# Row 1's input turned by VectorE's 32x32 block transpose, and its layer 0 two steps later

**Profiler page.** The page is one execution under the profiler, slowest core; times in us unless marked ns, Lnnn a source line. Parts: engine busy times, 40 slices in busy tenths (PEclk is TensorE's granted clock), DMA queues, the critical chain, the costliest instruction groups (busy, mean ns, idle before and its releaser), DMA issues.

```text
span 64.8 us, 1076 instructions
## 1 busy us (share of the span) xinstructions
PE 60.7 (94%) x288; PEld 48.9 (75%) x288; DVE 48.1 (74%) x97; ACT 37.8 (58%) x74; POOL 28.9 (45%) x34
## 2 busy tenths in 40 slices
PE   5987999999999999999999999999999999999930
PEld 2316888888888888888888888888888888889920
DVE  0135376887699587399999979979899947898660
ACT  0283366699987973997779644466444853453000
POOL 4711459368758577877555950000007193004000
PEclk9999999999999999999999999999999999999999
DMA  0499999999779900000000000000000000000224
GB/s 0 83 276 365 241 357 337 334 301 290 98 254 379 314 26 0 0 10 0 0 0 0 0 0 0 0 0 0 10 0 0 0 0 0 0 0 0 81 95 147
DMA packets 8438, 6.48 MB, mean 100 GB/s; under 512 B 1265, under 2 KB 7026, under 8 KB 8434
## 3 DMA queue, kind: packets, MB, share of 16 engines
q1 hardware_dynamic: 7552, 5.51, 29.4%
q0 software_dynamic: 160, 0.52, 2.2%
q10 hardware_dynamic: 722, 0.40, 2.0%
HBM read 5.91 MB, written 0.52 MB: 99 GB/s over the span
## 4 chain that ended last, share of the span: by engine, by line
PE 85%; DMA 6%; DVE 4%; issue 1%; DVEq 0%
PE up_ps L680 9%; PE gate_ps L683 8%; PE up_ps L686 8%; PE up_ps L683 8%; PE gate_ps L680 8%; PE gate_ps L686 8%; PE acc_ps L697 7%; PE acc_ps L699 7%; PE acc_ps L696 7%; DMA b_nat<-in_L_cond_Bs 6%; DVE out_sb L548 2%; PE gate_ps L750 2%; DVE x2T L593 1%; PE up_ps L632 1%; PE gate_ps L612 1%; PE up_ps L731 1%
## 5 line engine op out<-in xcount | busy, mean ns | idle before, releaser
L303 POOL TENSOR_TENSOR w_lo<-w_raw,w_hi 128x512 fp32r<-128x512 f32 x15 | 19.4, 1293 | 10.9 <-ACT w_hi L377 7.8
L406 ACT ACTIVATE gelu_g<-gate_ps 128x512 f32<-128x512 f32 x24 | 14.3, 599 | 14.9 <-PE gate_ps L686 14.2
L542 DVE TENSOR_TENSOR h_lo<-up_ps,h_hi 128x512 fp32r<-128x512 f32 x23 | 15.7, 681 | 0.2
L534 DVE SCALAR_TENSOR_TENSOR up_ps<-up_ps,route_w,gelu_g 128x512 f32<-128x512 f32 x15 | 11.4, 757 | 5.5 <-PE up_ps L686 5.2
L399 ACT ACTIVATE h_hi<-up_ps 128x512 fp32r<-128x512 f32 x23 | 13.7, 595 | 0.6 <-DVE up_ps L532 0.6
L680 PE MATMUL up_ps<-x_hi,w_hi 128*128 128x512 f32 x24 | 9.3, 394 | 0.0
L683 PE MATMUL gate_ps<-x_hi,w_lo 128*128 128x512 f32 x24 | 9.2, 390 | 0.0
L686 PE MATMUL up_ps<-x_lo,w_hi 128*128 128x512 f32 x24 | 9.2, 390 | 0.0
L683 PE MATMUL up_ps<-x_hi,w_lo 128*128 128x512 f32 x24 | 9.2, 389 | 0.0
L680 PE MATMUL gate_ps<-x_hi,w_hi 128*128 128x512 f32 x22 | 8.6, 390 | 0.0
L686 PE MATMUL gate_ps<-x_lo,w_hi 128*128 128x512 f32 x22 | 8.6, 389 | 0.0
(11 more groups left out here) (127 smaller groups left out, 82.5 us busy)
## 6 DMA issues: line engine op xcount, KB each, us to landing
w_raw<-in_L_cond_skill_gate SPq DMA_DIRECT2D x4, 256.0 KB, 4.5
w_raw<-in_L_cond_skill_up SPq DMA_DIRECT2D x4, 256.0 KB, 4.8
w_raw<-in_L_cond_skill_down SPq DMA_DIRECT2D x4, 256.0 KB, 5.2
gw<-in_L_cond_weight SPq DMA_DIRECT2D x2, 512.0 KB, 5.9
x_nat<-in_x SPq DMA_DIRECT2D x2, 256.0 KB, 4.7
w_raw<-in_L_cond_shared_gate POOLq DMA_DIRECT2D x1, 256.0 KB, 4.6
w_raw<-in_L_cond_shared_down SPq DMA_DIRECT2D x1, 256.0 KB, 4.9
w_raw<-in_L_cond_shared_up POOLq DMA_DIRECT2D x1, 256.0 KB, 5.4
```

The source lines that it names most:

```text
L303: nc.gpsimd.tensor_tensor(w_lo[:, ws, m], w_raw[:, ws, m], w_hi[:, ws, m].bitcast(F32), ALU.subtract).then_inc(w_lo_ready, 1)
L406: nc.scalar.activation(gelu_g[:, s % GELUS], gate_ps[s % GATES][:], ACT.Gelu_apprx_tanh) \
L534: nc.vector.scalar_tensor_tensor(up[:], up[:], route_w[:, b, k - 1:k], gelu_g[:, s % GELUS], ALU.mult, ALU.mult).then_inc(h_ready, 1)
L542: nc.vector.tensor_tensor(h_lo[:, s % H_SLOTS], up_ps[s % UPS][:], h_hi[:, s % H_SLOTS].bitcast(F32), ALU.subtract).then_inc(h_lo_ready, 1)
```

**Starting point.**

| | before |
|---|---|
| time, median of 3 (range) | 66.57 us (66.56 to 66.58) |
| profiled execution, its time / its span | 66.63 us / 64.8 us |
| TensorE matmul busy (PE) | 60.7 us, 94% |
| VectorE (DVE) | 48.1 us, 74% |
| ScalarE (ACT) | 37.8 us, 58% |
| GpSimd (POOL) | 28.9 us, 45% |
| chain that ended last | PE 85%, DMA 6%, DVE 4% |
| granted TensorE clock | full in all 40 slices |
| DMA | 8438 packets, 6.48 MB, of them 1265 under 512 B |

**Task.**

```python
# layer 0: base matrix plus a mixture of LoRA adapters, folded into one matrix per row
x = x + einsum('btc,oc->bto', x, W_base) + b_base + 2.0 * lora(x, cond, As, Bs)
# layer 1: shared MLP plus the two experts with the largest cond (128 -> 512 -> 128 each)
x = x + sum_k w_k * ((gelu(x @ gate_k) * (x @ up_k)) @ down_k)
# layers 2 and 3: a masked matrix per row, mixed by cond, and a bias; residual each
x = x + x @ W2(cond).T + bias2
x = x + x @ W3(cond).T + bias3
```

**Modification.** Row 1's x is no longer loaded with 512-byte rows and transposed by TensorE. Four DMAs, queued behind the layer 2 and 3 weights and ahead of row 1's experts, put each 32-feature piece (128 bytes) into `x_sq`; VectorE's `transpose` turns all 32x32 squares in step 7 into `xT1` (in SBUF). ScalarE makes `xT_hi` in step 8 (before: step 3, from PSUM), GpSimd makes `xT_lo` in step 8 (before: VectorE, step 4). `w0_hi` and `w0_lo` move from step 4 to step 3, layer 0 of row 1 from step 7 to step 9, and the splits of row 1's expert weights three steps later.

```diff
+    SQ = 32
+    QD = P // SQ
...
-        x_nat = sb("x_nat", [P, B, NT, D])
+        x_nat = sb("x_nat", [P, NT, D])
+        x_sq = sb("x_sq", [P, T])
+        xT1 = sb("xT1", [P, T])
...
-        SPLIT_AT = {1 + 3 * n + m: (ws, m) for n, ws in enumerate(range(1, NSETS)) for m in range(3)}
-
-        ROW1_IN, ROW1_SPLIT, ROW1_AT = 2, 3, 7
+        SPLIT_AT = {1 + 3 * n + m + (3 if ws > 2 else 0): (ws, m) for n, ws in enumerate(range(1, NSETS)) for m in range(3)}
+
+        ROW1_SPLIT, X1T_AT, ROW1_AT = 3, 7, 9
 
         SUMS_AT = {s: 2 if s in (10, 12, 14, 16) else 1 for s in range(6, 18)}
         MASK_AT, X2_AT, FOLD_AT, W23_AT, OUT0_AT = 18, 19, 20, 22, 23
...
         def _(sp):
             x_v = x.rearrange("b (p n) d -> b p n d", n=NT)
             sp.dma_start(b_nat[:], lora_b.rearrange("e (q l) r -> q e (l r)", l=BL)).then_inc(lora_b_in, 16)
-            sp.dma_start(x_nat[:, 0], x_v[0]).then_inc(x_in[0], 16)
+            sp.dma_start(x_nat[:], x_v[0]).then_inc(x_in[0], 16)
             sp.dma_start(w_raw[:, 0, 2].rearrange("p (c d) -> p c d", c=NC),
                          shared_down.rearrange("(c p) d -> p c d", p=P)).then_inc(w_in[0][2], 16)
-            sp.dma_start(x_nat[:, 1], x_v[1]).then_inc(x_in[1], 16)
 
             def fetch_experts(b):
                 for k in range(2):
...
                 sp.dma_start(gw[:, layer], w.rearrange("g o t -> o g t")).then_inc(gw_in, 16)
             sp.dma_start(bias2_col[:], bias_l2.rearrange("(p a) -> p a", a=1)).then_inc(bias2_in, 16)
             sp.dma_start(bias3_row[:, 0], bias_l3.partition_broadcast(P)).then_inc(bias3_in, 16)
+
+            x_q = x[1].rearrange("(a j) (i d) -> i a j d", a=SQ, i=QD)
+            for i in range(QD):
+                sp.dma_start(x_sq[i * SQ:(i + 1) * SQ].rearrange("a (j d) -> a j d", d=SQ), x_q[i]) \
+                    .then_inc(x_in[1], 16)
             fetch_experts(1)
 
             out_v = out.rearrange("b (p n) d -> b p n d", n=NT)
...
             for s in range(STEPS):
                 if s in SPLIT_AT:
                     split_lo(*SPLIT_AT[s])
-                if s == ROW1_SPLIT + 1:
+                if s == ROW1_SPLIT:
                     pool.wait_ge(w0_ready, 2)
                     pool.wait_ge(w0_hi_ready, 1)
                     nc.gpsimd.tensor_tensor(w0_lo[:], w0_eff[:, 1], w0_hi[:].bitcast(F32), ALU.subtract) \
                         .then_inc(w0_lo_ready, 1)
+                if s == X1T_AT + 1:
+                    pool.wait_ge(xT1_ready, 1)
+                    pool.wait_ge(xT_hi_ready, 1)
+                    nc.gpsimd.tensor_tensor(xT_lo[:], xT1[:], xT_hi[:].bitcast(F32), ALU.subtract) \
+                        .then_inc(xT_lo_ready, 1)
                 if s == ROW1_AT:
                     x1_whole(0)
                 if s == HALF + 1:
...
                 if s in SPLIT_AT:
                     w_split(*SPLIT_AT[s])
                 if s == ROW1_SPLIT:
-                    act.wait_ge(xT_ps_ready, 3)
-                    nc.scalar.activation(xT_hi[:], xT_ps[1][0][:], ACT.Copy).then_inc(xT_hi_ready, 1)
-                if s == ROW1_SPLIT + 1:
                     act.wait_ge(w0_ready, 2)
                     nc.scalar.activation(w0_hi[:], w0_eff[:, 1], ACT.Copy).then_inc(w0_hi_ready, 1)
+                if s == X1T_AT + 1:
+                    act.wait_ge(xT1_ready, 1)
+                    nc.scalar.activation(xT_hi[:], xT1[:], ACT.Copy).then_inc(xT_hi_ready, 1)
                 if s == ROW1_AT + 1:
                     x1_upper(1)
                 if s == FOLD_AT:
...
                     group_sums(sum(n for t, n in SUMS_AT.items() if t < s), SUMS_AT[s])
                 if s == ROW1_SPLIT:
                     layer0_weight(1)
-                if s == ROW1_SPLIT + 1:
-                    dve.wait_ge(xT_ps_ready, 3)
-                    dve.wait_ge(xT_hi_ready, 1)
-                    nc.vector.tensor_tensor(xT_lo[:], xT_ps[1][0][:], xT_hi[:].bitcast(F32), ALU.subtract) \
-                        .then_inc(xT_lo_ready, 1)
+                if s == X1T_AT:
+
+                    dve.wait_ge(x_in[1], QD * 16)
+                    nc.vector.transpose(xT1[:].rearrange("p (n a q) -> p q n a", n=NT, q=QD),
+                                        x_sq[:].rearrange("p (q n d) -> p q n d", q=QD, n=NT)).then_inc(xT1_ready, 1)
                 if s == ROW1_AT + 1:
                     x1_lower(1, 0)
                 if s == X2_AT:
...
                         product(s, m, HI_HI, True, False)
                         product(s, m, HI_LO, False, False)
                         product(s, m, LO_HI, False, True)
-                if s == ROW1_IN:
-                    transpose_x(1, range(NT))
                 if s == ROW1_AT:
                     layer0_row1()
                 if s == FOLD_AT:
```

More of the change, by code:

```diff
@@ L145, in cond_resid_kernel @@
         bT_ps = misc_ps
-        xT_ps = [[gate_ps[0], gate_ps[1]], [acc_ps[1], acc_ps[1]]]
+        xT_ps = [gate_ps[0], gate_ps[1]]
         w0_ps = [up_ps[0], misc_ps]
@@ L176, in cond_resid_kernel @@
         xT_ready = sem("xT_ready")
+        xT1_ready = sem("xT1_ready")
         b_lr_ready = sem("b_lr_ready")
@@ L372, in _ @@
                 act.wait_ge(xT_ps_ready, half + 1)
-                nc.scalar.activation(xT[:, ts], xT_ps[0][half][:, ts], ACT.Copy).then_inc(xT_ready, 1)
+                nc.scalar.activation(xT[:, ts], xT_ps[half][:, ts], ACT.Copy).then_inc(xT_ready, 1)
             def w_split(s, m):
@@ L607, in keep_busy, with transpose_x @@
                     mm(busy_ps[:, 0:n], ones_bf16[:, 0:P], ones_bf16[:, 0:n], start=True, stop=True)
-            def transpose_x(b, ns):
-                pe.wait_ge(x_in[b], 16)
+            def transpose_x(ns):
+                pe.wait_ge(x_in[0], 16)
                 for n in ns:
-                    last = nc.tensor.transpose(xT_ps[b][2 * n // NT][:, n * P:(n + 1) * P], x_nat[:, b, n], ident[:])
+                    last = nc.tensor.transpose(xT_ps[2 * n // NT][:, n * P:(n + 1) * P], x_nat[:, n], ident[:])
                 last.then_inc(xT_ps_ready, 1)
@@ L651, in _ @@
             last.then_inc(bT_ps_ready, 1)
-            transpose_x(0, range(0, NT // 2))
-            transpose_x(0, range(NT // 2, NT))
+            transpose_x(range(0, NT // 2))
+            transpose_x(range(NT // 2, NT))
             layer0_base(0)
```

**Forecast.** The prediction took TensorE, busy for 94% of the span, to bound the kernel. It summed 66.57 us + 0 (transposes removed) + 0.5 (serial path before layer 0 of row 1) = 67.1 us, range 66.5 to 67.7.

**Effect.** The edit cost 1.9% of the run time.

| | before | after |
|---|---|---|
| time, median of 4 (range) | 66.56 us (66.56 to 66.58) | 67.80 us (67.70 to 67.88) |
| ratio | | 1.0186, 95% interval 1.0171 to 1.0201 |
| profiled execution, its time / its span | 66.63 / 64.8 us | 67.86 / 66.1 us |
| PE busy | 60.7 us, 94% | 61.1 us, 92% |
| chain that ended last | PE 85%, DMA 6%, DVE 4% | PE 79%, DVE 7%, DMA 6%, POOL 2%, ACT 1% |

The change costs 1.24 us.

The account below looks back on a forecast made before the run.

Parts of the forecast that it names:

- Step 2: First down product of row 1: removing four transposes (0.60 us) only lengthens TensorE's wait for VectorE's h_lo; gain 0.
- The serial path before layer 0: Row 1, step 9: transpose, copy and subtraction end near 28.1 us, TensorE arrives at 27.67, matmuls start near 28.2; adds 0.5 us.
- the 128-byte loads as a risk only: 2,048 pieces must land by 25.5 us; estimated at 22 to 24 us, so not a term of the sum.
- ends near 26.15, if it costs some 0.65 us as its other 128x512 operations do: VectorE's block transpose behind step 7's group sum: starts at about 25.5 us, costs some 0.65 us.
- 0.5: Layer 0 of row 1: all three matmuls wait for GpSimd's subtraction and start near 28.2 us, adding 0.5 us.
- No winning back: After layer 0 of row 1: a saturated TensorE does not win back the 0.5 us.

**Why the direction was right and the size wrong.**

The change made the kernel 1.24 us slower, because layer 0 of row 1 waited for a serial path (VectorE's block transpose, ScalarE's copy, GpSimd's subtraction) and started 1.1 us after TensorE could have started it. With the whole path started one step earlier and everything else of the change kept, TensorE's trace shows no such wait, and the kernel took 66.57 us (median of five runs), as before the change. That run settles the main cause.

- **Step 2: nothing gained.** The prediction said that TensorE's four transposes stand in front of a wait for VectorE's h_lo that does not depend on them, so that their 0.60 us would become idle time. The outcome was right: without them the wait grew from 0.16 to 0.43 us, step 3 starts at 14.05 us in both traces, and the kernel with the path started one step earlier shows no gain left over. That it came to nothing so exactly was partly luck. The 0.16 us was the wait of a weight load; the h_lo matmul itself had started 0.23 us behind the one ahead of it, at TensorE's usual cadence. Without the transposes it started 0.11 us earlier, and the next matmul followed after 0.34 us instead of 0.23. The prediction reckoned neither.
- **The serial path before layer 0.** The prediction named it engine by engine and put TensorE's arrival at 27.67 us (27.71 in the trace), with the 128-byte loads as a risk only. Right: the loads were in by about 21.8 us, the transpose started at 25.48, and VectorE did not wait.
- **The step that failed: "ends near 26.15, if it costs some 0.65 us as its other 128x512 operations do".** This term of the sum, the price of the block transpose, was too small: it took 1.09 us and ended at 26.57. The other operations took 0.68 to 0.76 us around this place in the trace of before; they read and write neighbouring columns, and the transpose writes columns 16 bytes apart. When it wrote neighbouring columns, it took 0.70 us, close to the price reckoned, and TensorE started layer 0 about 0.4 us earlier. The Trainium skill's page Advanced Engine Details and Errata, under SBUF Cachelines, says that accesses which each touch a different 16-byte line pay a penalty; the trace agrees, with 1.09 against 0.70 us.
- **How 0.5 became 1.2.** The prediction started layer 0 at 28.2 us; the trace starts it at 28.80. Of the 0.60 between, about 0.41 is the copy, which started at 26.61 behind the transpose instead of 26.2 behind h_hi. The rest is mostly handing over: GpSimd started 0.14 us after the copy's end where no gap was reckoned, and TensorE 0.15 after the subtraction's end where 0.1 was. (The copy took 0.63 instead of 0.60 us and the subtraction 1.27 instead of 1.30.) The second matmul after the wait then followed 0.31 instead of 0.23 us behind the first, another 0.08.
- **No winning back.** The prediction said that a saturated TensorE does not win the lost time back. Right: the down product of step 9, right behind layer 0, is 1.20 us late and the whole kernel 1.24.

Part of the loss is a matter of order. With the wait for xT_lo moved behind the two matmuls that do not read it, the kernel took 67.3 us, 0.5 less. The later place of layer 0 was a rival for the cause. Put into the kernel before by itself, it left no such wait in the profiled execution of 66.60 us; three of its eight runs took 66.81 to 67.22 us, which is not explained, but the kernel with the path started one step earlier has the same place and took 66.52 to 66.62 us in its second timing.

**What to carry to other kernels.**

Before work is taken off a saturated engine, look at what the engine waits for right behind it: where an independent wait follows, the saved time turns into idle time. When an operand's preparation is moved to other engines, add up the serial path with every hand-over, and start it as early as its data allows: here one step earlier took the whole loss away. Do not price a layout operation by the element count alone: the step of its writes belongs to the price.

**What the runs showed of the hardware that was not expected.**

- A 128x512 four-byte block transpose on VectorE took 0.70 us when it wrote neighbouring columns (two profiles) and 1.08 to 1.11 us when it wrote columns 16 bytes apart (four profiles).
- The first 128x512 matmul after a wait of TensorE took 0.47 to 0.51 us in the profile instead of 0.39, and the next followed 0.30 to 0.34 us behind it instead of 0.23, at a full granted clock. It need not be the wait: in the kernel before, the first such matmul behind TensorE's four transposes, without a wait between, also took 0.47 us, and the next followed after 0.31. The cause was not tested.
- Some 2,000 more packets of 128 bytes cost the DMA engines nothing that shows: the main queue went from 7552 to 9520 packets for the same 5.51 MB, and its share of the engines' time from 29.4% to 29.6%. With the loads of before unchanged and only layer 0 moved, that share was 30.9% in another profile.
